# The maximum pass may run two groups ahead of the scores instead of one

**Trace summary.** The page is one execution under the profiler, slowest core; times in us unless marked ns, Lnnn a source line. Parts: engine busy times, 40 slices in busy tenths (PEclk is TensorE's granted clock), DMA queues, the critical chain, the costliest instruction groups (busy, mean ns, idle before and its releaser), DMA issues. The chain is left out here.

```text
span 1809.2 us, 28224 instructions
## 1 busy us (share of the span) xinstructions
PE 1561.8 (86%) x9809; PEld 900.5 (50%) x9809; DVE 1170.5 (65%) x3512; ACT 817.9 (45%) x1857; POOL 358.2 (20%) x469
## 2 busy tenths in 40 slices
PE   4789999999999999999999998999999999439930
PEld 3444554545454445555455555554555554328820
DVE  3674666758568566776667878787878873413326
ACT  1125455354435445354554654565544637013312
POOL 1001111012111211013220131122114104035532
PEclk9769999999999999999998998899988989569975
DMA  3311111112112021210111124011101000014441
GB/s 82 70 36 33 31 37 34 25 36 82 36 37 48 2 83 36 48 37 33 53 24 31 35 107 166 19 31 31 26 15 49 20 2 13 21 39 125 118 106 47
DMA packets 69416, 86.18 MB, mean 48 GB/s; under 512 B 12955, under 2 KB 54954, under 8 KB 68761
## 3 DMA queue, kind: packets, MB, share of 16 engines
q1 hardware_dynamic: 65176, 79.07, 16.6%
q0 software_dynamic: 4096, 5.30, 0.9%
HBM read 31.72 MB, written 29.43 MB: 34 GB/s over the span
## 5 line engine op out<-in xcount | busy, mean ns | idle before, releaser
L1462 DVE CUSTOM_DVE_ANT_0 tile_ps<-tile_ps,late_key 128x128 f32<-128x128 f32 (+7 forms) x1024 | 757.5, 782 | 307.2 <-PE tile_ps L1087 302.5
L914 ACT ACTIVATE probs<-score_ps 128x512 f32<-128x512 f32 (+3 forms) x1536 | 671.6, 494 | 613.8 <-PE score_ps L1106 602.5
L699 POOL TENSOR_SCALAR_AFFINE_SELECT probs<-probs 128x512 f32<-128x512 f32 x256 | 166.2, 650 | 976.5 <-ACT probs L914 976.2
L1106 PE MATMUL score_ps<-stack,latent 98*128 98x512 f32 (+2 forms) x768 | 268.5, 403 | 23.9 <-ACT probs L914 17.1
L1087 PE MATMUL tile_ps<-stack,q_all 96*128 96x512 f32 (+2 forms) x768 | 241.8, 406 | 19.2 <-DVE max_of L1462 18.0
L1087 PE MATMUL tile_ps<-latent,stack 96*128 96x512 f32 (+2 forms) x768 | 231.4, 394 | 13.9 <-DVE max_of L1462 9.2
L1106 PE MATMUL score_ps<-q_all,stack 104*128 104x512 f32 (+2 forms) x768 | 233.7, 389 | 2.4 <-ACT probs L914 2.1
L1087 PEld LDWEIGHTS tile_ps<-stack,q_all 96*128 96x128 f32 x768 | 134.2, 206 | 138.5 <-DVE max_of L1462 92.3
L1106 PEld LDWEIGHTS score_ps<-stack,latent 98*128 98x128 f32 x768 | 136.6, 189 | 133.4 <-ACT probs L914 68.5
L1087 PEld LDWEIGHTS tile_ps<-latent,stack 96*128 96x128 f32 x768 | 125.5, 198 | 119.6 <-DVE max_of L1462 89.2
L1106 PEld LDWEIGHTS score_ps<-q_all,stack 104*128 104x128 f32 x768 | 138.7, 200 | 78.3 <-ACT probs L914 56.0
(11 more groups left out here) (164 smaller groups left out, 1214.7 us busy)
## 6 DMA issues: line engine op xcount, KB each, us to landing
stack<-q_high SPq DMA_DIRECT2D x128, 128.0 KB
stack<-q_low SPq DMA_DIRECT2D x64, 128.0 KB
q_all<-q_scratch SPq DMA_DIRECT2D x48, 128.0 KB
stack<-k_scratch SPq DMA_DIRECT2D x192, 32.0 KB
expert_in<-slots_in SPq DMA_DIRECT2D x8, 516.0 KB, 5.7
q_scratch<-products SPq DMA_DIRECT2D x8, 512.0 KB, 3.1
slots_in<-attended SPq DMA_DIRECT2D x2, 2048.0 KB, 10.7
token_out<-attended SPq DMA_DIRECT2D x2, 2048.0 KB, 18.6
```

The costliest lines, as they stand in the source:

```text
L699: pool.affine_select(out=part, in_=part, compare_op=ALU.is_ge, fill=0.0, base=0, pattern=[[0, GROUP], [1, P]], channel_multiplier=-1).then ...
L914: act.activation(probs[:, GROUP * (quad % PROBS) + h, off:], score_ps[:, s.bank, off:], ACT.Exp, scale=KDIM ** -0.5 if s.g < FIRST2 else H ...
L1106: pe.matmul(bank_at(s)[:, start:], keys_of(s.g, h, ROWS2, slice(P * kb, P * (kb + 1))), queries_of(s.g, h, ROWS2, slice(BANK * c + start, ...
L1462: ins = dve.tensor_tensor_reduce(row, row, late_key[:, SEQ - keys:], 1.0, MASKED, ALU.add, ALU.max, max_of[:, h, qb:qb + 1])
```

**Timings so far.**

- time, median of 3 runs: 1811.76 us (1807.65 to 1814.9)
- the profiled execution: its time, its span: 1810.96 us, 1809.2 us
- TensorE busy (matmuls): 1561.8 us, 86%
- VectorE busy: 1170.5 us, 65%
- of that the row maxima (line 1462), 1024 of them: 757.5 us
- ScalarE busy: 817.9 us, 45%
- GpSimd busy: 358.2 us, 20%
- mean granted TensorE clock: 0.922

**Computes.**

```python
# first layer
attn = jnp.einsum('bqhd,bkhd->bhqk', q_blhd, k_blhd) / jnp.sqrt(HD)
attn = jax.nn.softmax(jnp.where(mask, attn, neg_inf), axis=-1)
y_blhd = jnp.einsum('bhqk,bkhd->bqhd', attn, v_blhd)
...
# second layer
scores = jnp.einsum('bqhd,bkhd->bhqk', q, k) / math.sqrt(hd)
scores = jnp.where(causal, scores, -1e9)
probs = jax.nn.softmax(scores, axis=-1)
attn = jnp.einsum('bhqk,bkhd->bqhd', probs, v).reshape(Bb, Tt, d) @ Wproj
...
# then layernorm, a top-2 router over 8 experts, and the experts' two matmuls
```

**Change tried.** The bound on how far the maximum pass may run ahead becomes a constant, and goes from one group to two. An assertion that holds only for one group is dropped. As the plan is laid from this bound, the order of all later steps on every engine comes out different. The number of buffers and the work of each step stay as they are.

```diff
+AHEAD = 2
...
         g = self.item // len(self.items)
-        if g < ALL and g <= score_g + 1 and g in self.loaded:
+        if g < ALL and g <= score_g + AHEAD and g in self.loaded:
             found.append((max(tile, self.loaded[g]), 0 if self.dve < self.pe + 1200 else 2.5, "max", 0))
...
             self.special.append((self.dve + 60, "rows", g, None))
-            if 2 <= g + 1 < FIRST2 and g + 1 not in self.loaded:
-                raise AssertionError
             if g == 0:
```

**After the run.** Change in run time: +0.56%.

The kernel became slower: 1822.44 us (median of 20, 1810.99 to 1833.63) against 1813.47 us (median of 20, 1807.65 to 1819.49), a ratio of 1.0056 with a 95% interval of 1.0039 to 1.0073. The profiled execution after took 1828.1 us with a span of 1826.4 us, 17.2 us more than the span before of 1809.2.

The account below looks back on a forecast made before the run. TensorE was taken to bound both attention layers, busy 94%. From 1811.8 us, 24 us won in the second layer and nothing counted elsewhere gave 1788 us, 1762 to 1813 in 8 cases of 10; faster by over 0.5% with 0.68.

Parts of the forecast that it names:

- little to win in the first layer: First layer: TensorE's direct waits of maxima on VectorE are 27.2 us in all, many paid for either way.
- the ring and the transfers: Second layer: slot reloads, only after the old group's values, and transfers still hold the maxima back; half the gain expected.
- The gain of 24 us: Second layer: more slack for a group's maxima absorbs VectorE bursts, cutting TensorE's idle time and lowered clock; 24 us expected.
- the half of 46 us: Second layer, 960 to 1540 us: losing only the first layer's 5.5% would win 46 us; half expected, 24 us.
- The second layer's slow stretches: At 1380 and 1460 us: next group's maxima unfinished after router steps took VectorE; TensorE idles 3 us, clock 0.81 and 0.86.
- The way to the other side: Behind the last group: delayed router and layer steps pile up, ten such us, none won: 1822 us; slower by over 0.5%: 0.13.
- The last scores alone: Last group: scores run without maxima, yet TensorE was busy 18.9 of 20 us, so a longer such stretch costs little.

**Why the prediction was wrong.**

**What was foretold and what came.** 1788 us, between 1762 and 1813, with two chances in three of faster. It came out at 1822.4 us against 1813.5, slower by 0.56%.

**The main cause.** In the first layer the new lists place a group's first maximum matmuls before the reload of its ring slot, the one of three buffers that takes the group's operands, has landed. The plan, from which the lists are laid, reckons 7.7 us from ready operands to a loaded slot; on the chip it took 9.4 to 11.0 us where TensorE was waiting for it. TensorE, which takes its list in order, stood 12 times, 22.4 us in all. After 8 of the 12 stands its granted clock over the next 7 us averaged only 0.53 to 0.76, so that the clock between 140 and 900 us fell from 1.00 to 0.98. With the same lists and a reload of 8 transfers instead of 12 (operands are left out, so it computes other numbers) the kernel took 1788.5 us against 1814.7, and with the full reload but an honest time for it in the plan 1794.3 us. Such waits were down to 0.8 us in the first of these runs and gone in the second, and the clock was 1.00 in both. Before the change the same error in the plan was harmless: the first maximum matmuls came 28.8 to 44.0 us after the operands were ready.

**The step that failed.** The prediction said that there was little to win in the first layer, and left it at that: it counted it as nothing. It named the ring and the transfers as a bound on the run ahead, which would halve the gain, and never asked what TensorE does on reaching that bound. In a fixed list it stands still, and all ready work behind it stands too. From its first to its last score matmul the first layer took 841.5 us instead of 802.8, 38.7 more; with two ahead in the first layer alone it took 32.1 more. With the change's own lists and the shorter reload it took 802.9 us, so the whole of the loss goes with the late reload.

**The gain of 24 us.** It was the half of 46 us, and the halving was a guess. The size came out near: once the reload was no longer awaited, the profiled span was 18.5 us shorter than before with the honest reload time and 23.6 with the shorter reload. The place was only partly right. With the honest time the second layer got 23.8 us shorter, but 42 maximum matmuls, 12 us of TensorE's time, had moved ahead of its border; the first layer got 5.2 us longer and held them. By an estimate from these numbers some 12 us were won in the second layer and some 7 in the first, where nothing had been forecast. TensorE was then busy 1548.5 us instead of 1561.8, for the same 9809 matmuls, and idle 5.2 us less. In the second layer its clock rose from 0.93 to 0.94, but over the whole execution it did not rise (0.920, 0.922 before), so the clock explains a part of the shorter busy time at most; the rest stays open. The reckoning also let the second layer begin at 960 us. By the trace before, the last score matmul of the first layer starts at 917.7 us, and for these 621 us the same reckoning gives 50 us, or 25 as the half.

**The second layer's slow stretches** (1380 and 1460 us before the change) were read as borders where the scores of a group are finished and the maxima of the next are not, as the router's steps hold VectorE. At 1380 us the trace shows otherwise. VectorE spent 15.6 of its 16.9 busy us there on maxima (window, busy us and number of VectorE's maximum instructions, TensorE's granted clock, DMA share, GB/s):

```profile
1380.00:1400.00 20.00, 15.61 (x48) 0.81 0.21 61
```

The maxima of the next group were finished at 1386.9 us (first line below), before ScalarE ran out of scores at 1387.4 us. They were late in being brought to the scores: their transposition came 4 us later in TensorE's list, and the transfer stood on SyncE's queue behind a reload (the line before it is a part of that reload). The first score matmul came 13.6 us after the maxima were finished. Meanwhile TensorE ran maxima of a further group, at VectorE's pace. The lines give start and length in us.

```profile
1386.63 0.26 DVE L1473 SCALAR_TENSOR_TENSOR max_parts<-max_of,max_parts 128x32 fp32r<-128x32 f32 x1
1390.84 0.30 PE L1094 MATMUL tile_ps<-ident,max_parts 128*128 128x128 f32 x1 [0.34 <-DVE max_of L1462]
1392.87 1.33 SPq L772 DMA_DIRECT2D stack<-k_scratch  x4
1394.24 1.31 SPq L783 DMA_DIRECT2D q_all<-max_rows  x2
1400.50 1.05 PE L1106 MATMUL score_ps<-q_all,stack 104*128 104x512 f32 x2
```

At 1460 us the maxima were indeed late, by 5 us (finished at 1473.2 us, ScalarE's last exponential ended at 1468.1), and the first score came another 9.6 us later; VectorE spent 13.9 of its 16.8 us on maxima. After the change the stretch at 1360 us is like the one at 1380 before: the maxima finished at 1363.5 us, their transfer went out at 1374.7 behind a reload, the first score came at 1382.2. More run ahead of the maxima does not shorten this way. What it costs no run measured.

**The way to the other side.** The prediction feared that layer and router steps would pile up behind the last group, and gave 1822 us for it. The time came out so, the mechanism did not: the rest after the last score took 271.7 us against 270.1. Nor did maxima crowd VectorE in the first layer: it was busy 487.9 of 760 us there, 502.7 before. The agreement is chance.

**The last scores alone** cost little, as foretold: TensorE was busy 19.7 of 20 us at 1520 us, and the part behind grew by 1.6 us only.

**What to carry to other kernels.**

Where engines run fixed lists laid out from estimated times, an estimate matters only where the list has no slack. A change that lets work run further ahead uses up slack, so ask first which transfer it now stands right behind, and measure that transfer from ready source to first use, issue time included. In this kernel 22.4 us of short stands of TensorE went with 38.6 us of lost time in the layer, the more as the clock fell after most of them, so a late first use was better than an early wait.

A small transfer that others wait for can be late because it stands behind a large one on the same queue. When an engine idles at a border between groups, look when the data were finished, and not only when they arrived, before putting it down to the engine that makes them.

A run-ahead limit is best not judged layer by layer: work crosses the border, and only the whole time counts.

**What was not expected of the hardware.**

Stands of 1.9 us on average and 3.4 us at most, in a TensorE stream that was otherwise busy 19 of 20 us, were followed by a half clock 8 times of 12; the other four times they were not. Twelve transfers of 128 KB took 7.5 us to issue on one queue in 5 of the 13 reloads after the change and up to 9.15 in the others, without any change of the program between them; in the one at 328 us two transfers together took 2.86 us to issue instead of 1.23. Together these may be why the times after scatter from 1811.0 to 1833.6 us, where before they kept within 1807.7 to 1819.5. The fastest of the 20 had a mean granted clock of 0.918, the slowest 0.904, but the highest of all, 0.920, belongs to one of 1824.3 us. That link is an inference; with the honest reload time and no such wait, four runs kept within 1792.4 to 1795.9 us.
